# Expert stages: the first half-batch normed by POOL and turned during the router, the first weight matrix in four parts

### What does this kernel compute?

```python
def _ffn(x, Wr, br, W1, b1, W2, b2, gamma, beta):      # both layers; B, S, D = 4, 1024, 256; E = 8; F = 512
    logits = jnp.mean(x, axis=1) @ Wr + br
    routing_weights = jax.nn.softmax(logits, axis=-1)
    expected_loads = routing_weights.sum(axis=0) * (N / B)
    scale = jnp.where(expected_loads > capacity, capacity / expected_loads, 1.0)
    routing_weights = jax.nn.softmax(routing_weights * scale, axis=-1)
    ...
    top_w, top_i = jax.lax.top_k(rw_tok, K)            # K = 2, the same two experts for all tokens of a sample
    top_w = jax.nn.softmax(top_w, axis=-1)
    h = jax.nn.gelu(jnp.einsum('nd,edf->enf', xf, W1) + b1[:, None, :], approximate=False)
    y = jnp.einsum('enf,efd->end', h, W2) + b2[:, None, :]
    ...
    out = jnp.einsum('ne,end->nd', w_dense, y).reshape(B, S, D)
    return _layer_norm(out + x, gamma, beta)
...
x = x + _L0_conv_ref(_ln_c(x), ...)                    # mLSTM mixer
t = t + _L0_ffn_ref(_ln_t(t), ...)                     # expert stage of layer 0
x = x + _L1_conv_ref(_ln_c(x), ...)                    # graph attention mixer
t = t + _L1_ffn_ref(_ln_t(t), ...)                     # expert stage of layer 1
```

### What was edited?

There are four parts. The first half-batch is normed by POOL ahead of its other work, not by VectorE after the router, and signals `u_first`; TensorE turns it before the router's last product rather than after it. The first weight matrix (batch 0, expert slot 0) is loaded in four transfers of 128 hidden features each, with its bias issued ahead of them, and ScalarE and VectorE split it in the same four parts, after the turned activations; TensorE waits for each part alone. The second matrix of batch 0 is split after the first unit of the first half-batch rather than ahead of it. The first matrices of batch 1 are split during half-batch 1 rather than 0 (those of batches 2 and 3 as before, during 2 and 4).

```diff
--- before.py
+++ after.py
@@ -1481,15 +1481,25 @@
     names = ("small_in lg_full sm_max sm_exp r_rw ld_full sm_max2 sm_exp2 r_top r_exp r_wexp wc_full idx_ok "
              "w1_in0 w1_in1 w2_in0 w2_in1 w1_hi w2_hi w1_split w2_split wc_read u_ready ut_full uf_hi "
              "uf_lo h_full g_ready h_lo b2_ready ub_ready y_full y_read y_stats y_rstd z_ready z_done "
-             "x_out v_var v_root").split()
+             "x_out v_var v_root u_first w1_q0 w1_q1 w1_q2").split()
     (small_in, lg_full, sm_max, sm_exp, r_rw, ld_full, sm_max2, sm_exp2, r_top, r_exp, r_wexp, wc_full, idx_ok,
      w1_in0, w1_in1, w2_in0, w2_in1, w1_hi, w2_hi, w1_split, w2_split, wc_read, u_ready, ut_full, uf_hi,
      uf_lo, h_full, g_ready, h_lo, b2_ready, ub_ready, y_full, y_read, y_stats, y_rstd, z_ready, z_done,
-     x_out, v_var, v_root) = (sem(L + n) for n in names)
+     x_out, v_var, v_root, u_first, *w1_q) = (sem(L + n) for n in names)
     w1_in, w2_in = (w1_in0, w1_in1), (w2_in0, w2_in1)
     NU = TOPK * FC
     NHF = 2 * B
     LAST = NHF - 1
+
+    QUARTERS = FC
+
+    def first_in(b, s):
+
+        return 32 * (b + 1) - (16 if s == 0 else 0)
+
+    def split_first(b, s):
+
+        return QUARTERS + b * TOPK + s
 
     def bank(unit):
 
@@ -1512,10 +1522,19 @@
 
         def load_first(b, chosen):
             if b >= 1:
-                sp.wait_ge(w1_split, TOPK * b)
+                sp.wait_ge(w1_split, split_first(b - 1, TOPK - 1))
             if b >= 2:
                 sp.wait_ge(g_ready, 2 * NU * (b - 1))
+            if b == 0:
+                e = chosen[0]
+                sp.dma_start(b1[:, 0, 0, :], A[L + "b1"][bass.ds(e, 1), :, :].rearrange(
+                    "o p f -> p (o f)")).then_inc(w1_q[0], 16)
+                for f in range(QUARTERS):
+                    sp.dma_start(s1[:, 0, :, f * P:(f + 1) * P], A[L + "w1"][bass.ds(e, 1), :, f * P:(f + 1) * P].rearrange(
+                        "o (k p) f -> p (o k) f", p=P)).then_inc((*w1_q, w1_in[0])[f], 16)
             for s, e in enumerate(chosen):
+                if b == 0 and s == 0:
+                    continue
                 sp.dma_start(s1[:, s, :, :], A[L + "w1"][bass.ds(e, 1), :, :].rearrange(
                     "o (k p) f -> p (o k) f", p=P)).then_inc(w1_in[s], 16)
                 sp.dma_start(b1[:, b % 2, s, :], A[L + "b1"][bass.ds(e, 1), :, :].rearrange(
@@ -1561,14 +1580,13 @@
         t.then_inc(lg_full, 1)
         pe.wait_ge(r_rw, 1)
         pe.matmul(ps[1][0:B, 0:NE], ones4[:, 0:B], rw[:, :], start=True, stop=True).then_inc(ld_full, 1)
-        pe.wait_ge(r_wexp, 1)
-        pe.matmul(ps[4][:, 0:B * TOPK], ones4[:, :], wexp[:, :, :].rearrange("b c s -> b (c s)"),
-                  start=True, stop=True).then_inc(wc_full, 1)
 
         def turn(h, k):
 
-            if k == 0:
-                pe.wait_ge(u_ready, tile(h, TH))
+            if k == 0 and h == 0:
+                pe.wait_ge(u_first, TH)
+            elif k == 0:
+                pe.wait_ge(u_ready, tile(h - 1, TH))
             if h >= 1:
                 pe.wait_ge(uf_lo, h * KC + k - 1)
             for j in range(TH):
@@ -1580,8 +1598,10 @@
             i, s, f = h * NU + j, j // FC, j % FC
             if j == 0:
                 pe.wait_ge(uf_lo, (h + 1) * KC)
-            if h % 2 == 0 and f == 0:
-                pe.wait_ge(w1_split, h // 2 * TOPK + s + 1)
+            if h == 0 and s == 0:
+                pe.wait_ge(w1_split, f + 1)
+            elif h % 2 == 0 and f == 0:
+                pe.wait_ge(w1_split, split_first(h // 2, s))
             if i >= 4:
                 pe.wait_ge(h_lo, i - 3)
             for k in range(KC):
@@ -1604,9 +1624,12 @@
                              [w2[:, h // 2 % 2, s, a, f, :] for a in (0, 1)], j == 0, j == NU - 1)
             t.then_inc(y_full, 1)
 
-        pe.wait_ge(wc_read, 1)
         turn(0, 0)
         turn(0, 1)
+        pe.wait_ge(r_wexp, 1)
+        pe.matmul(ps[4][:, 0:B * TOPK], ones4[:, :], wexp[:, :, :].rearrange("b c s -> b (c s)"),
+                  start=True, stop=True).then_inc(wc_full, 1)
+        pe.wait_ge(wc_read, 1)
         for h in range(NHF):
             for n in range(TH):
                 first(h, 2 * n)
@@ -1639,8 +1662,14 @@
             act.wait_ge(ut_full, h * KC + k + 1)
             act.activation(uf[:, h % 2, 0, k, :], ps[6 + k][:, :], ACT.Identity).then_inc(uf_hi, 1)
 
+        def first_quarters():
+            for f in range(QUARTERS):
+                act.wait_ge((*w1_q, w1_in[0])[f], 16 if f else 32)
+                act.activation(w1[:, 0, 0, 0, :, f * P:(f + 1) * P], s1[:, 0, :, f * P:(f + 1) * P],
+                               ACT.Identity).then_inc(w1_hi, 1)
+
         def first_weights(b, s):
-            act.wait_ge(w1_in[s], 32 * (b + 1))
+            act.wait_ge(w1_in[s], first_in(b, s))
             act.activation(w1[:, b % 2, s, 0, :, :], s1[:, s, :, :], ACT.Identity).then_inc(w1_hi, 1)
 
         def second_weights(b, s):
@@ -1669,14 +1698,15 @@
                 act.activation(y[:, h % 2, n, :], y[:, h % 2, n, :], ACT.Identity, scale=yrstd[:, h % 2, n:n + 1],
                                bias=ybias[:, h % 2, n:n + 1]).then_inc(z_ready, 1)
 
-        first_weights(0, 0)
         for k in range(KC):
             turn_part(0, k)
-        first_weights(0, 1)
+        first_quarters()
         for h in range(NHF):
             b = h // 2
             for j in range(NU):
                 hidden(h, j)
+                if h == 0 and j == 0:
+                    first_weights(0, 1)
                 if j == 1 and h >= 2:
                     normalise(h - 2)
                 if j in (3, 5) and h < LAST:
@@ -1687,7 +1717,7 @@
                         second_weights(0, s)
                     elif h % 2 == 1 and b + 1 < B:
                         second_weights(b + 1, s)
-                if j in (4, 7) and h % 2 == 0 and b + 1 < B:
+                if j in (4, 7) and h in (1, 2, 4) and b + 1 < B:
                     first_weights(b + 1, j // 6)
                 if front is not None and h == LAST - 1 and j == 5:
                     front.high_weights()
@@ -1731,7 +1761,8 @@
 
             if h % 2 == 0:
                 pool.wait_ge(b2_ready, h // 2 + 1)
-            pool.wait_ge(u_ready, tile(h, TH))
+            if h >= 1:
+                pool.wait_ge(u_ready, tile(h - 1, TH))
             for n in range(TH):
                 pool.tensor_tensor(y[:, h % 2, n, :], u[:, h % 2, n, :], b2[:, h // 2 % 2, :],
                                    ALU.add).then_inc(ub_ready, 1)
@@ -1744,6 +1775,12 @@
             pool.tensor_tensor(sm[:, i, :], sm[:, 0 if i == 1 else 2, :], K["half" if i == 5 else "neg_half"],
                                ALU.pow).then_inc(v_root, 1)
 
+        if sums is not None:
+            pool.wait_ge(sums, 1)
+        for n in range(TH):
+            pool.tensor_scalar(u[:, 0, n, :], row(X, n), K["ln_mean"][:, n:n + 1], K["ln_rstd"][:, n:n + 1],
+                               ALU.subtract, ALU.mult).then_inc(u_first, 1)
+        pool.drain()
         with_bias(0)
         pool.wait_ge(small_in, 32)
         with_bias(1)
@@ -1823,8 +1860,14 @@
             dve.tensor_scalar(u[:, h % 2, n, :], X[:, t, :], K["ln_mean"][:, t:t + 1], K["ln_rstd"][:, t:t + 1],
                               ALU.subtract, ALU.mult).then_inc(u_ready, 1)
 
+        def first_quarters():
+            for f in range(QUARTERS):
+                dve.wait_ge(w1_hi, f + 1)
+                dve.tensor_tensor(w1[:, 0, 0, 1, :, f * P:(f + 1) * P], s1[:, 0, :, f * P:(f + 1) * P],
+                                  w1[:, 0, 0, 0, :, f * P:(f + 1) * P], ALU.subtract).then_inc(w1_split, 1)
+
         def first_weights(b, s):
-            dve.wait_ge(w1_hi, b * TOPK + s + 1)
+            dve.wait_ge(w1_hi, split_first(b, s))
             dve.tensor_tensor(w1[:, b % 2, s, 1, :, :], s1[:, s, :, :], w1[:, b % 2, s, 0, :, :],
                               ALU.subtract).then_inc(w1_split, 1)
 
@@ -1904,18 +1947,17 @@
             dve.drain()
             dve.tensor_tensor(sm[:, 6, :], sm[:, 4, :], xneg[:, :], ALU.mult).then_inc(front.scaled, 1)
 
-        for n in range(TH):
-            front_norm(0, n)
-        first_weights(0, 0)
         for k in range(KC):
             turn_part(0, k)
-        first_weights(0, 1)
+        first_quarters()
         for n in range(TH):
             front_norm(1, n)
         for h in range(NHF):
             b = h // 2
             for j in range(NU):
                 low_hidden(h, j)
+                if h == 0 and j == 0:
+                    first_weights(0, 1)
                 if h >= 1:
                     if j < TH and h < LAST:
                         front_norm(h + 1, j)
```

### What did one profiled run look like?

One profiled execution on the slowest core, in us unless ns is written; L12 is line 12 of the kernel. 1 busy time (PEld: TensorE's weight loads), 2 busy tenths in 40 slices (PEclk: granted clock), 3 DMA queues, 4 the chain that ended last, 5 costly groups with the idle time before them and its releaser, 6 DMA issues.

```text
span 1291.0 us, 23087 instructions
## 1 busy us (share of the span) xinstructions
PE 1081.8 (84%) x8176; PEld 751.8 (58%) x8224; DVE 947.2 (73%) x2176; ACT 778.4 (60%) x1483; POOL 682.7 (53%) x740
## 2 busy tenths in 40 slices
PE   4487978898788978895489989999989984899996
PEld 2255655676556665774256656666656562566664
DVE  5568878788878888775476675688888785666654
ACT  2767675858666766662366657375656542766662
POOL 1225465556565655678026547565656662246566
PEclk9798999899998999797699989999999996999998
DMA  7000000000000000000412300051515342223101
GB/s 260 1 1 1 2 1 2 1 1 1 2 1 1 2 1 1 2 2 1 132 57 59 86 2 1 1 99 35 113 34 108 56 90 75 74 75 107 34 18 50
DMA packets 96574, 51.22 MB, mean 40 GB/s; under 512 B 70703, under 2 KB 91315, under 8 KB 96331
## 3 DMA queue, kind: packets, MB, share of 16 engines
q1 hardware_dynamic: 96042, 49.15, 14.9%
q10 hardware_dynamic: 416, 0.59, 0.1%
HBM read 28.75 MB, written 4.19 MB: 26 GB/s over the span
## 4 chain that ended last, share of the span: by engine, by line
PE 20%; issue 10%; POOL 7%; POOLq 6%; DVE 6%; DVEq 2%; ACT 1%
PE ps L85 6%; PE ps L86 6%; PE ps L87 6%; POOLq L2297 2%; POOLq L2304 2%; POOL m_y L2305 1%; POOL y L1736 1%; PE ps L1575 1%; DVEq L1867 1%; DVE u L1823 1%; POOL y L1720 1%; POOL y L1723 1%; POOL X L1726 1%; POOLq L2322 1%; DVE w L1839 1%
## 5 line engine op out<-in xcount | busy, mean ns | idle before, releaser
L85 PE MATMUL ps<-w,hp 128*128 128x256 f16 x768 | 210.8, 274 | 12.2 <-ACT m_y L2232 5.0
L86 PE MATMUL ps<-w,hp 128*128 128x256 f16 x768 | 210.7, 274 | 0.0
L87 PE MATMUL ps<-w,hp 128*128 128x256 f16 x768 | 210.6, 274 | 0.0
L1858 DVE TENSOR_TENSOR hp<-ps,hp 128x512 f16<-128x512 f32 x128 | 88.1, 688 | 80.3 <-ACT ps L1662 80.2
L1661 ACT ACTIVATE hp<-ps,b 128x512 f16<-128x512 f32 x128 | 88.7, 693 | 62.9 <-PE ps L87 60.7
L723 ACT ACTIVATE m_dbuf<-m_lw,m_cols 128x128 f32<-128x128 f32 x256 | 72.9, 370 | 58.4 <-PE m_lw L445 58.1
L85 PE MATMUL ps<-uf,w 128*128 128x512 f16 x256 | 99.8, 390 | 6.6 <-DVE uf L1833 6.6
L86 PE MATMUL ps<-uf,w 128*128 128x512 f16 x256 | 99.7, 389 | 0.0
L87 PE MATMUL ps<-uf,w 128*128 128x512 f16 x256 | 99.1, 387 | 0.0
L85 PEld LDWEIGHTS ps<-w,hp 128*128 128x128 f16 x768 | 75.6, 98 | 33.1 <-issue 8.6
L1736 POOL TENSOR_TENSOR y<-u,b 128x256 f32<-128x256 f32 x64 | 50.4, 819 | 71.1 <-DVE b L1852 68.8
(11 more groups left out here) (360 smaller groups left out, 3429.3 us busy)
## 6 DMA issues: line engine op xcount, KB each, us to landing
s<-in_e_w SPq DMA_DIRECT2D x32, 512.0 KB, 4.4
out<-X SPq DMA_DIRECT2D x7, 512.0 KB, 3.0
X<-in_x SPq DMA_DIRECT2D x3, 1024.0 KB, 10.6
sb<-in_e_b SPq DMA_DIRECT2D x16, 128.0 KB, 6.0
X<-in_x SPq DMA_DIRECT2D x2, 512.0 KB, 6.5
m_sz<-in_blocks SPq DMA_DIRECT2D x1, 1024.0 KB, 9.0
m_xa<-in_w_up ACTq DMA_DIRECT2D x1, 512.0 KB, 5.7
m_xa<-in_w_up SPq DMA_DIRECT2D x1, 512.0 KB, 8.0
```

The source lines that it names most:

```text
L85: pe.matmul(out, a[0], b[0], start=start, stop=False)
L86: pe.matmul(out, a[0], b[1], start=False, stop=False)
L87: return pe.matmul(out, a[1], b[0], start=False, stop=stop)
L1858: dve.tensor_tensor(hp[:, h % 2, 1, j, :], bank(i)[:, :], hp[:, h % 2, 0, j, :], ALU.subtract).then_inc(h_lo, 1)
```

### What were the times without the change?

| | |
|---|---|
| time, median of 3 runs | 1301.44 us (1294.79 to 1306.26) |
| the profiled execution | 1292.85 us, span 1291.0 us |
| granted TensorE clock, mean | 0.929 of full speed |
| busy PE / PEld / DVE / ACT / POOL | 1081.8 / 751.8 / 947.2 / 778.4 / 682.7 us |
| share of the span | 84% / 58% / 73% / 60% / 53% |
| busy in 620 to 636 us: PE, DVE, ACT, POOL | 3.95, 6.73, 4.21, 1.44 us |
| busy in 636 to 656 us: PE, DVE, ACT, POOL | 17.23, 15.18, 18.19, 2.07 us |

### What was expected?

The prediction took TensorE to wait idle for the head's chain, ScalarE to bind the first half-batch and TensorE later halves. Two stages at 4.1 us each took 8.2 us off 1301.44, giving 1293.2 us, range 1287 to 1299.

### Faster or slower?

The edit saved 0.59% of the run time.

| | before | after |
|---|---|---|
| median | 1300.12 us (1292.93 to 1306.64, 20 runs) | 1290.28 us (1285.85 to 1299.77, 20 runs) |
| ratio | | 0.9941, 95% interval 0.9916 to 0.9967 |
| profiled execution / its span | 1292.85 / 1291.0 us | 1291.60 / 1289.8 us |
| granted TensorE clock, mean | 0.929 | 0.926 |

The ratio is a gain of 7.7 us (0.0059 x 1300.12), the difference of the medians 9.8. The two profiled executions differ by only 1.2 us, since the mixer ahead of the first expert stage, which the change does not touch, ended 5.82 us later in the one of after: its first router product starts at 629.96 us, not 624.14. The profiled execution of before was as fast as the fastest of its timed ones (1292.93 us). Both stages are therefore read from their own start, the router's first product. It starts at 1082.65 (before) and 1084.98 (after) in the second stage.

The account below looks back on a forecast made before the run.

Parts of the forecast that it names:

- ScalarE's stream adds 1.0 us: First half-batch, bound by ScalarE: the next batch's first weights, about 0.95 us of its stream, leave ahead of its last unit.
- What is left is the transfer of the first quarter, 3.1 us gained: Head of each expert stage: activations stand ready before the weights, only the first quarter's transfer remains; first product 3.1 us earlier.
- a slower router: Router: POOL's norm slows VectorE's small steps, one part of the way to 1.5 us lost per stage, 1304.5 us.
- It keeps its lead: First half-batch after the first product: ScalarE binds and keeps the 3.1 us lead; second product starts about 4.1 us earlier.
- The moved weights are worth 0.95 us of ScalarE's stream: First half-batch: the next batch's first weights, 1.09 us busy, about 0.95 us of ScalarE's stream, leave ahead of its last unit.
- Later halves take the moved weights for nothing: Half-batches after the first: TensorE binds them, so the moved weights cost 0 us there.

### Why the time was right, and where the sum was not

The prediction said that the chain in front of the first product of the experts shrinks by 3.1 us in each of two expert stages, that ScalarE's stream adds 1.0 us, and that 8.2 us come off: 1293.2 us, range 1287 to 1299. Measured were 1290.28 us, ratio 0.9941 (0.9916 to 0.9967), and 7.3 us in the traces. Time and direction were right; two steps were off in the first stage, and one was wrong in both.

**The main cause.** The first product of the experts starts earlier: 9.53 us instead of 12.03 after the router's first product in the first stage, 8.40 instead of 11.62 in the second. That takes both halves of the head change. With the first half-batch normed by VectorE after the router again, the product stood at 11.63 and 11.61 us and the time was 1298.87 us; with the first matrix in one transfer and one split again it stood at 12.35 and 11.27 us and the time was 1299.10 us. Each ratio to the kernel before was 0.997, the full change 0.994; the intervals of these ratios overlap. Timed on one occasion, though, these two kernels took 1298.87 and 1299.10 us, and two that keep both halves (one with the moved batch-1 weights put back, one with extra transposes on TensorE during the router) 1292.18 and 1291.57 us. Two inputs met at one product with about the same delay, so moving one alone moved little: from router to router, the mixer of layer 1 included, it took 458.51 us before, 458.46 and 458.91 with one half undone, and 455.02 with both; from the second router to the last product 195.78, then 195.21 and 194.86, and 191.95 with both. (Of the 458.91 us a fall of the clock behind half-batch 4 made 1.7.) With the moved batch-1 weights alone undone the stages kept 3.61 and 3.17 us of the 3.49 and 3.83 gained.

**"What is left is the transfer of the first quarter, 3.1 us gained": right in the second stage (3.22 us), wrong in the first (2.50).** In the second stage POOL had normed the half-batch before the router, and the path was transfer, ScalarE's quarter, VectorE's quarter. In the first stage POOL starts only with the router, and its norm took 4.84 us, 1.21 us for each tile, so that the half-batch did not stand ready before the weights, as the prediction held. The turns began at 634.94 and held TensorE until the router's last product could start at 636.84, 6.88 us after the router's first, against 5.44 before (629.58 less 624.14). VectorE, whose list has the copy of that product's result ahead of the turned activations, reached them at 637.73 and the first quarter at 638.93, 1.11 us after ScalarE had started on it; in the second stage it was 0.45 us. That is 0.66 of the 1.13 us by which the first stage's product comes later than the second's. The rest is that the quarter was issued 5.70 us after the router's first product and not 5.16. About half of this, 0.25 us, is a slower router: one 4x8 step of VectorE took 0.40 us instead of 0.15. The prediction named a slower router only as a way to a loss. POOL's norm is what slows it: the step took 0.15 us again when VectorE did the norm, and 0.39 to 0.41 us in all four kernels with POOL's norm in the router. The Trainium skill, SBUF — State Buffer, section Who interferes with whom, says that a VectorE instruction with two SBUF inputs contends with a GpSimd instruction that reads SBUF. The trace agrees for this step, a tensor_tensor of two SBUF inputs, but not for the two 4x1 tensor_tensor steps at 634.15 and 634.35 us: they took 0.13 and 0.15 us, as before the change, though POOL's norm ran until 634.89. Why one grew and the others did not is not shown.

**"It keeps its lead": missed in the first stage.** There the granted clock rose at about 15.3 us after the router's first product in both kernels, from 0.50 to full. The products therefore ran 5.8 us at the low level instead of 3.3, and the lead of 2.50 us was 1.29 at the next turn. In the second stage the rise moved along (17.6 to 14.3 us) and the lead stayed at 3.3. What the low clock costs in the end is less: with extra transposes on TensorE during the router the clock of the first stage rose at about 11.9 us and half-batch 1 was turned 1.68 us earlier, but the first product with the second matrices came only 0.36 us earlier, partly because the first GELU came 0.5 us later. Against the kernel before, the change made that product start 2.22 us earlier in the first stage and 4.24 in the second, where the prediction had 4.1 for both. The stretches of the changed kernel that show the clock, first stage then second (the columns are the stretch, its length, busy us and instructions of PE, PEld, DVE, ACT and POOL, the granted clock, the DMA share and GB/s):

```profile
639.50:645.00 5.50, 5.50 (x14) 1.93 (x15) 3.44 (x9) 4.16 (x7) 0.00 (x0) 0.50 0.84 233
645.20:648.00 2.80, 2.80 (x16) 1.55 (x15) 1.57 (x3) 2.48 (x5) 0.00 (x0) 1.00 0.98 340
...
1093.40:1098.90 5.50, 5.50 (x14) 1.93 (x15) 3.67 (x9) 4.53 (x7) 0.00 (x0) 0.50 0.77 243
1099.30:1102.00 2.70, 2.70 (x16) 1.48 (x15) 1.43 (x3) 2.34 (x5) 0.00 (x0) 1.00 0.84 275
```

Against the kernel before:

```profile
636.00:639.00 3.00, 2.83 (x7) 1.04 (x8) 2.63 (x6) 1.60 (x3) 0.00 (x0) 0.50 1.03 277
639.20:642.00 2.80, 2.80 (x14) 1.26 (x13) 0.88 (x2) 2.38 (x5) 0.00 (x0) 0.97 1.08 388
...
1094.30:1099.80 5.50, 5.50 (x14) 1.92 (x15) 3.21 (x6) 3.31 (x5) 0.00 (x0) 0.50 0.83 244
1100.00:1103.00 3.00, 3.00 (x16) 1.55 (x15) 1.15 (x2) 2.57 (x5) 0.00 (x0) 0.97 0.44 158
```

**"The moved weights are worth 0.95 us of ScalarE's stream": right.** The gain grew by 0.93 us in both stages between the turn of half-batch 1 and the second matrices, and not at all (1.28 and 1.27 us in the first stage) when the weights were put back.

**"Later halves take the moved weights for nothing": wrong.** In both stages the turn of half-batch 2 gained 0.64 us more, since TensorE waited 0.72 instead of 1.35 us for VectorE's norm, and the turn of half-batch 3 gave 1.06 us back. The second moved split stands on VectorE just ahead of the sums of the output norm; POOL's root came later by that, ScalarE waited 1.55 us for it instead of 0.39, and TensorE 0.93 us at the turn, where it had not waited. With the weights back in half-batch 0, ScalarE waited 0.41 us and the turn not at all. TensorE as the busiest engine (22.00 of 22 us busy from 678 to 700 us of the kernel before) does not make work on the others free: there it had no wait to absorb it, and in-order lists pass a delay on. In sum the move is small: against the kernel with the weights put back it is worth 0.52 us at the turn of half-batch 3 and 0.54 at that of half-batch 7 in the first stage, and 0.66 us in the second. (From router to router the first stage shows -0.12 us, since the mixer of layer 1, the same in both, took 0.66 us less there.)

**What I had not counted and what kept the sum near.** In the first stage 1.28 us more came between half-batches 3 and 6, at the turn of half-batch 6, where TensorE waited 3.31 instead of 4.59 us for VectorE. There some of VectorE's steps beside POOL took less time, such as this one:

```profile
749.36 0.74 DVE L1889 TENSOR_SCALAR v_sm<-v_mv 128x8 f32<-128x8 f32 x1
```

before the change, and after it

```profile
753.33 0.17 DVE L1932 TENSOR_SCALAR v_sm<-v_mv 128x8 f32<-128x8 f32 x1
```

Close behind it a split of second weights took 1.27 instead of 1.74 us, while a norm of one tile between them took 0.91 instead of 0.40. From the step shown to the end of the norm that the turn waits for it took 8.45 us before and 7.22 after, which is 1.23 of the 1.28 us. Behind that turn the clock stood at 0.50 for 3.4 us instead of 6.8, and by the turn of half-batch 7 the gain had grown by another 0.46 us. Without the 1.28 us the two stages would have gained 6.0 us: that the sum came out at 7.3, near the 8.2 predicted, is in part luck. From the turn of half-batch 5 to that of 6 the first stage took 25.2 us in the four profiled kernels with POOL's early norm and 26.5 in the two without it; what sets it was not tested.

### What carries over to other kernels?

When an engine waits for a product of two inputs, look at when each would be ready without the other: if they are close, a change of one alone shows almost nothing, and the two together show the gain. Work moved to an idle engine still stands in somebody's in-order list; ask what comes right behind it there, as with the turns ahead of the router's last product and the split ahead of the sums. Read a change from marks relative to the start of its own stage, since a mixer that ended 5.8 us later hid a gain of 7.3 us in the two profiled spans, and take the last mark at the end of that stage: the untouched mixer behind it moved a difference by 0.7 us.

### What did the runs show of the hardware that was not expected?

- POOL's tensor_scalar with two operations took 1.21 us for a tile of 128x256 in float32, with VectorE doing only small steps beside it, and the same in both stages; VectorE's took 0.41 us (the median of its 64).
- While TensorE ran transposes its clock did not rise, but a full clock lasted longer with them. In the first stage TensorE of the kernel filled with transposes was busy 4.08 of 4.30 us and stayed at 0.50; the rise came 3.4 us earlier than in the changed kernel, only after the products of the experts had begun (at 9.55 and 9.53 us). Ahead of the second stage the clock had risen in all six kernels during the mixer's last products, 2.8 to 3.6 us before the router's first product. In the five without the fill it fell at most 0.7 us after that product, in the filled one only 6.7 us after it, and 1.7 us before the first product of the experts, which ran at 0.50. The rows below are the filled kernel's and, under them, the changed kernel's. The Trainium skill, TensorE: Matmul & The Clock Gate, Part 4, says that the full clock does not engage for transposes; the stretch at 0.50 in the first stage agrees, the second stage does not. Each of these is one trace.

```profile
1088.00:1096.00 8.00, 4.41 (x35) 3.37 (x34) 4.33 (x23) 2.15 (x8) 0.00 (x0) 0.94 0.14 39
...
1087.00:1093.30 6.30, 2.57 (x12) 2.06 (x10) 3.78 (x19) 2.38 (x7) 0.00 (x0) 0.50 0.26 71
```

- A granted clock can fall for a while in the middle of a stage with almost the same idle time. With the first matrix in one transfer, TensorE waited 1.95 us at the turn of half-batch 4 and the products after it repeated every 0.43 us until about 718 us, which cost 1.7 us; the changed kernel waited 1.92 us at the same turn and kept the full clock. The kernel filled with transposes waited 1.94 us there and its clock fell too. The spread of the times goes with the clock: the six executions of the changed kernel under 1287 us had a mean granted clock of 0.931 to 0.934, the five over 1297 us one of 0.921 to 0.928.
